# Four DRAM sums and four output tiles for the experts of a fused Mamba-2 and mixture-of-experts layer

### What does this kernel compute?

```python
xn = _layernorm(x)                       # x: 2 x 2048 x 256
out = x + attn(xn) + ffn(xn)

# ffn: 32 experts (and 32 empty ones), 8 of 64 per token, at most 128 tokens per expert
scores = softmax(xn @ w_cls.T);  topk_idx = top_k(scores + bias, 8)
w = scores[topk_idx] / sum * 1.5
buf[e, pos] = xn[token]                  # pos < 128, in order of the tokens
y[e] = (silu(g) * u) @ w_down[e],  g, u = split(buf[e] @ w_gate_up[e])
ffn = sum_k w[k] * y[expert k of token] * (1 + sum of the empty experts' w)

# attn: projection, causal convolution of 4 taps, state-space scan with 64 heads,
# gate, RMS norm, output projection
```

### What was edited?

The experts' outputs go to four sums and four output tiles in turn, so a scatter or a tile waits for the scatter four experts earlier and no longer for the one two earlier. The output tiles are now slices of `t3`, a work tile of the routing stage. The copy of the input to `res_dram` and the clearing of the other sums move from the first stage to the head of the routing stage. After the loop GpSimd issues two DMAs that add the third sum to `res_dram` and the fourth to `odd_dram`; before it adds `odd_dram` to `res_dram` in the first scan, it waits for both.

```diff
 stage_a, SyncE
-                    if q == 0:
-                        sp.dma_start(res_dram[0:TOK, :], hid_rows).then_inc(stores, 16)
-                        sp.dma_start(odd_dram.rearrange("(t p) d -> p t d", p=P),
-                                     zrow[:, 0:HID].unsqueeze(1).to_broadcast([P, NT + 1, HID])).then_inc(stores, 16)
 stage_b_c_d, routing, SyncE
+                sp.dma_start(res_dram[0:TOK, :], hid_rows).then_inc(c_store, 16)
+                for part in (odd_dram, third_dram, fourth_dram):
+                    sp.dma_start(part.rearrange("(t p) d -> p t d", p=P),
+                                 ssq[:, 0:HID].unsqueeze(1).to_broadcast([P, NT + 1, HID])).then_inc(c_store, 16)
                 sp.wait_ge(coef_ok, 1)
...
-                sp.wait_ge(c_store, 16)
+                sp.wait_ge(c_store, 80)
 stage_b_c_d, loop over the experts
-        ye = [sb(f"ye{i}", [P, HID]) for i in range(2)]
+        NY = 4
+        ye = [t3[:, i * HID:(i + 1) * HID] for i in range(NY)]
-        sums = (res_dram, odd_dram)
+        sums = (res_dram, odd_dram, third_dram, fourth_dram)
 GpSimd
-                    pool.wait_ge(scattered[e % NB], 16 * (e // NB + 1))
+                    pool.wait_ge(scattered[e % NY], 16 * (e // NY + 1))
...
-                    if e >= 2:
-                        summed(e - 2)
+                    if e >= NY:
+                        summed(e - NY)
                     pool.wait_ge(ye_ok, e + 1)
-                    pool.indirect_dma_start(sums[e % 2], bass.IndirectOffsetOnAxis(ap=idx[:, e:e + 1], axis=0),
-                                            ye[e % 2][:, :], None, compute_op=ALU.add).then_inc(scattered[e % NB], 16)
+                    pool.indirect_dma_start(sums[e % NY], bass.IndirectOffsetOnAxis(ap=idx[:, e:e + 1], axis=0),
+                                            ye[e % NY], None, compute_op=ALU.add).then_inc(scattered[e % NY], 16)
                     if e + NX - 1 < E:
                         gather(e + NX - 1)
-                summed(E - 2)
-                summed(E - 1)
+                for e in range(E - NY, E):
+                    summed(e)
+                for into, part in ((res_dram, third_dram), (odd_dram, fourth_dram)):
+                    pool.dma_start(into[0:TOK, :], part[0:TOK, :], accum_op=ALU.add, max_dma_last_dim=4 * HID).then_inc(v["halved"], 16)
 VectorE
-                    if e >= 2:
-                        dve.wait_ge(scattered[(e - 2) % NB], 16 * ((e - 2) // NB + 1))
+                    if e >= NY:
+                        dve.wait_ge(scattered[e % NY], 16 * (e // NY))
 scan of the first sequence, GpSimd
+                pool.wait_ge(v["halved"], 32)
                 pool.dma_start(v["res_dram"][0:TOK, :], v["odd_dram"][0:TOK, :], accum_op=ALU.add,
                                max_dma_last_dim=4 * HID).then_inc(v["joined"], 16)
```

More of the change, by code:

```diff
@@ L80, in build @@
         res_dram = nc.dram_tensor("res_dram", [TOK + CAP, HID], F32).ap()
-        odd_dram = nc.dram_tensor("odd_dram", [TOK + CAP, HID], F32).ap()
+        odd_dram, third_dram, fourth_dram = (nc.dram_tensor(n, [TOK + CAP, HID], F32).ap() for n in ("odd_dram", "third_dram", "fourth_dram"))
         acs_dram = nc.dram_tensor("acs_dram", [H, 3, B, L], BF16).ap()
@@ L95, in build @@
         segL = [sb(f"segL{i}", [ROWS, 2, SEG], BF16) for i in range(2)]
-        joined = top.enter_context(signals(nc))("joined")
+        whole = top.enter_context(signals(nc))
+        joined, halved = whole("joined"), whole("halved")
         with ExitStack() as ab:
@@ L114, in stage_a @@
     logit, dtv, cst, par, ssq = v["logit"], v["dtv"], v["cst"], v["par"], v["ssq"]
-    xrow_dram, res_dram, odd_dram, hid_rows = (v[n] for n in ("xrow_dram", "res_dram", "odd_dram", "hid_rows"))
+    xrow_dram, res_dram, hid_rows = (v[n] for n in ("xrow_dram", "res_dram", "hid_rows"))
     W_in, conv_w, conv_b, norm_w, w_cls = v["W_in"], v["conv_w"], v["conv_b"], v["norm_w"], v["w_cls"]
@@ L197, in _ @@
                     sp.dma_start(cbt_dram[b][:, c0:c0 + 4, :], CBT[:, 4 * q:4 * q + 4, :]).then_inc(stores, 16)
-                    if q == 0:
-                        sp.dma_start(res_dram[0:TOK, :], hid_rows).then_inc(stores, 16)
-                        sp.dma_start(odd_dram.rearrange("(t p) d -> p t d", p=P),
-                                     zrow[:, 0:HID].unsqueeze(1).to_broadcast([P, NT + 1, HID])).then_inc(stores, 16)
-                sp.wait_ge(stores, 16 * (4 + NT // LQ + 4 * NQ))
+                sp.wait_ge(stores, 16 * (2 + NT // LQ + 4 * NQ))
             @block.gpsimd
@@ L479, in stage_b_c_d @@
     xrow_dram, w_gate_up, w_down = v["xrow_dram"], v["w_gate_up"], v["w_down"]
-    res_dram, odd_dram = v["res_dram"], v["odd_dram"]
+    res_dram, odd_dram, third_dram, fourth_dram = v["res_dram"], v["odd_dram"], v["third_dram"], v["fourth_dram"]
+    hid_rows, ssq = v["hid_rows"], v["ssq"]
     with ExitStack() as cx:
@@ L777, in stage_b_c_d @@
         actT = [sb(f"actT{i}", [P, CAP]) for i in range(2)]
-        ye = [sb(f"ye{i}", [P, HID]) for i in range(2)]
+        NY = 4
+        ye = [t3[:, i * HID:(i + 1) * HID] for i in range(NY)]
         gathered = [sem(f"gathered{i}") for i in range(NX)]
-        w_in, scattered = ([sem(f"{n}{i}") for i in range(NB)] for n in ("w_in", "scat"))
+        w_in = [sem(f"w_in{i}") for i in range(NB)]
+        scattered = [sem(f"scat{i}") for i in range(NY)]
         xgT_mm, xgT_ok, gu_mm, sg_ok, act_ok, dn_mm, ye_ok = (sem(n) for n in (
             "xgT_mm", "xgT_ok", "gu_mm", "sg_ok", "act_ok", "dn_mm", "ye_ok"))
-        sums = (res_dram, odd_dram)
+        sums = (res_dram, odd_dram, third_dram, fourth_dram)
         T2 = [pre[0], pre[1]]
@@ L894, in _ @@
                     dve.wait_ge(gathered[e % NX], 16 * (e // NX + 1))
-                    if e >= 2:
-                        dve.wait_ge(scattered[(e - 2) % NB], 16 * ((e - 2) // NB + 1))
-                    nc.vector.tensor_scalar(ye[e % 2][:, :], Y2[e % 2][:, :], xg[e % NX][:, HID + e:HID + e + 1], None, ALU.mult).then_inc(ye_ok, 1)
+                    if e >= NY:
+                        dve.wait_ge(scattered[e % NY], 16 * (e // NY))
+                    nc.vector.tensor_scalar(ye[e % NY], Y2[e % 2][:, :], xg[e % NX][:, HID + e:HID + e + 1], None, ALU.mult).then_inc(ye_ok, 1)
 def stage_e(nc, v):
-    ident, ssq, segR, segL, joined, odd_dram = (v[n] for n in ("ident", "ssq", "segR", "segL", "joined", "odd_dram"))
+    ident, ssq, segR, segL, joined, halved, odd_dram = (v[n] for n in ("ident", "ssq", "segR", "segL", "joined", "halved", "odd_dram"))
     grp_dram, acs_dram, res_dram, out_rows = v["grp_dram"], v["acs_dram"], v["res_dram"], v["out_rows"]
```

### What does the profiler show before the change?

The page is one execution under the profiler, slowest core; times in us unless marked ns, Lnnn a source line. Parts: engine busy times, 40 slices in busy tenths (PEclk is TensorE's granted clock), DMA queues, the critical chain, the costliest instruction groups (busy, mean ns, idle before and its releaser), DMA issues. The chain is left out here.

```text
span 3027.7 us, 58673 instructions
## 1 busy us (share of the span) xinstructions
PE 2608.1 (86%) x18173; PEld 2223.8 (73%) x18173; DVE 2537.3 (84%) x4155; ACT 1919.0 (63%) x3436; POOL 2257.4 (75%) x1724
## 2 busy tenths in 40 slices
PE   4408555999999999999999769999999999999997
PEld 3307544888888888887888658888888888888886
DVE  7797315999799989898999869998989799979897
ACT  2301215777677767776777667776777677767775
POOL 3292764888788878887888648887888788878886
PEclk9757787999999999999999979999999999999998
DMA  6401576000000000000000130000000000000001
GB/s 195 180 7 54 148 164 162 18 14 17 15 17 14 17 15 17 14 17 15 16 15 17 46 119 17 14 17 15 17 14 17 14 17 14 17 15 17 14 17 57
DMA packets 99145, 121.82 MB, mean 40 GB/s; under 512 B 13318, under 2 KB 75440, under 8 KB 98224
## 3 DMA queue, kind: packets, MB, share of 16 engines
q1 hardware_dynamic: 82764, 95.51, 9.9%
q0 software_dynamic: 10256, 13.11, 2.6%
q10 hardware_dynamic: 5780, 9.02, 1.0%
HBM read 83.38 MB, written 42.61 MB: 42 GB/s over the span
## 5 line engine op out<-in xcount | busy, mean ns | idle before, releaser
L1424 DVE TENSOR_TENSOR dec<-dec,CBT_e 128x512 f32<-128x512 f32 x516 | 677.2, 1312 | 9.9 <-ACT dec L1313 9.9
L1411 DVE SCALAR_TENSOR_TENSOR conv<-psX,gr,conv 128x256 f32<-128x256 f32 x1560 | 637.1, 476 | 50.8 <-ACT conv L1296 35.2
L1215 POOL TENSOR_TENSOR xdec<-xdt,gr 128x512 f32<-128x512 f32 x258 | 274.6, 1064 | 452.8 <-DVE xdt L1418 420.3
L1572 PEld LDWEIGHTS psYd<-xdt,dec 128*128 128x128 f32 x4096 | 497.1, 195 | 12.9 <-issue 0.3
L1572 PE MATMUL psYd<-xdt,dec 128*128 128x64 f32 x4096 | 494.8, 275 | 0.0
L1313 ACT ACTIVATE dec<-psSeg 128x512 f32<-128x512 f32 x520 | 312.1, 600 | 260.9 <-PE psSeg L1544 259.3
L1233 POOL TENSOR_TENSOR Sp_lo<-S,Sp_hi 128x512 fp32r<-128x512 f32 x240 | 394.3, 1643 | 36.4 <-ACT Sp_hi L1339 36.4
L1219 POOL TENSOR_TENSOR xt<-xt,gr 128x512 f32<-128x512 f32 x258 | 377.0, 1461 | 0.0
L1229 POOL TENSOR_TENSOR y<-y,xt 128x512 f32<-128x512 f32 x256 | 341.1, 1332 | 0.5 <-DVE y L1444 0.5
L1236 POOL TENSOR_TENSOR y<-y,zs 128x512 f32<-128x512 f32 x256 | 335.2, 1309 | 1.3
L1296 ACT ACTIVATE conv<-psX,gr 128x256 f32<-128x256 f32 x520 | 278.1, 561 | 17.0 <-PE psX L1521 15.9
(11 more groups left out here) (255 smaller groups left out, 6477.2 us busy)
## 6 DMA issues: line engine op xcount, KB each, us to landing
wgu<-in_L_ffn_w_gate_up SPq DMA_DIRECT2D x32, 256.0 KB, 3.0
wst<-in_L_attn_W_in ACTq DMA_DIRECT2D x16, 512.0 KB, 3.8
wst<-in_L_attn_W_out SPq DMA_DIRECT2D x16, 512.0 KB, 4.0
wst<-in_L_attn_W_in SPq DMA_DIRECT2D x16, 512.0 KB, 3.8
gr<-grp_dram SPq DMA_DIRECT2D x18, 272.0 KB, 2.8
grp_dram<-grp SPq DMA_DIRECT2D x1, 4352.0 KB, 14.8
odd_dram<-zrow SPq DMA_DIRECT2D x1, 4224.0 KB, 27.0
segL<-acs_dram SPq DMA_DIRECT2D x264, 12.0 KB
```

What stands on the lines that cost most here:

```text
L1215: nc.gpsimd.tensor_tensor(xdec[n % 2][:, :, :], xdt[n % 2][:, :, :], per_head(n, 2), ALU.mult).then_inc(xdec_ok, 1)
L1411: nc.vector.scalar_tensor_tensor(cacc[q % 2][:, j, :], x_bank(G, q, j)[:, k:k + SEG], const(q, j, k), cacc[q % 2][:, j, :], ALU.mult, ALU. ...
L1424: nc.vector.tensor_tensor(d, d, CBT[:, chunk(n), :].unsqueeze(1).to_broadcast([P, HH, P]), ALU.mult).then_inc(m_ok, 1)
L1572: mm = nc.tensor.matmul(psYd[:, h, :], dec[(n // SG) % 2][:, n % SG, h, :], xdt[n % 2][:, h, :], start=True, stop=True)
```

### What were the times without the change?

| | |
|---|---|
| median of 3 runs | 3030.61 us (3028.14 to 3037.4) |
| span of the profiled execution | 3027.7 us |
| its granted TensorE clock, mean | 0.938 |
| busy PE / DVE / POOL / ACT | 86% / 84% / 75% / 63% |
| first stage | 0 to 119 us |
| routing stage | 119 to about 335 us |
| loop over the experts, first to last scatter | 345.5 to 444.9 us |
| loading stage of the first sequence | 453.8 to 477 us |
| first scan begins | 478 us |

### What was expected?

The prediction took GpSimd's issue to bound the experts' loop, and the added transfers to delay the loading stage behind it. Its terms, -6 + 6 + 17 + 6 = +23 us, gave 3053 us, range 3035 to 3076.

### Faster or slower?

The kernel now needs 1.6% more time.

The changed kernel takes 3083.2 us (3079.06 to 3087.65, 4 runs), the kernel before, timed beside it, 3033.86 us (3028.14 to 3037.4). The ratio is 1.0165, with a 95% interval of 1.0151 to 1.0179: some 49 us slower, where +23 us and at most 3076 us were forecast.

The account below looks back on a forecast made before the run.

Parts of the forecast that it names:

- In the loop the output tiles do not bind, GpSimd's issue does.: Experts' loop: GpSimd issues back to back, 3.17 us per expert, so two more tiles and sums give nothing there.
- The last six experts get some 6 us faster, as GpSimd's waits for the output go.: End of the experts' loop, gathers run out: GpSimd waits 1.64 us against 0.30 of plain issue; all such waits about 6 us.
- The clears at the head of the routing stage cost nothing, and their removal from the first stage brings nothing.: Routing and first stages: 16 MB of clears move to where DMA is idle; both the move and the removal count as zero.
- The issue of the two transfers costs 6 us.: Behind the loop: GpSimd issues two 4 MB accumulating transfers before the stage can close; the existing one takes 3.03 us to issue.
- some 55 us of DMA then run into the loading stage: Loading stage: transfers run beside its 7.14 MB of loads; at half speed, the part waited for comes some 17 us later.
- GpSimd stalls 6 us more before its first scan step.: Before the first scan step: GpSimd must see both transfers land and stalls perhaps 6 us more.
- The rival, in which nothing is lost: Loads keep pace, transfers land in time, tail and issue cancel: about 3031 us; chance of within 0.3% 0.10.
- the forecast 17 us: Loading stage: the delay of the loads it waits for, if they run at half speed beside the accumulations.

### Why was the prediction right in direction and wrong in mechanism?

The measured loss is 49 us because the stage that loops over the experts stays open until GpSimd's own two 4 MB accumulating transfers have landed, one after the other. The instruction that waits is GpSimd's DRAIN, which the trace shows for each engine at the end of a stage: it lasts 5.29 us before the change and 29.3 us with one such transfer in flight. In the changed kernel GpSimd holds back the second transfer for 24.9 us, until the first has landed, and its drain then takes 27.5 us. With both left out the kernel takes 3027.9 us beside 3029.34 before (ratio 0.999, 0.9981 to 1.0000); with one of them 3052.21 (1.0065); with both 3083.2 (1.0165). In the profiles one transfer adds 25.0 us between the last scatter and the next stage, two add 51.0.

- *In the loop the output tiles do not bind, GpSimd's issue does.* Right. Two sums and tiles more left the steady pace as it was: a scatter of 1.59 us, a gather of 0.98, 0.30 idle after each. First to last scatter went from 97.9 to 97.4 us; in four variants of the changed kernel, altered only in the transfers behind the loop, it took 91.2 to 96.6.
- *The last six experts get some 6 us faster, as GpSimd's waits for the output go.* Too large. The last six scatter intervals went from 16.4 to 15.5 us; in those four variants they took 11.5 to 15.4, so the gain in the profiles is 1 to 5 us. In the changed kernel VectorE no longer waits for a scatter there, but it waits 1.8 to 2.4 us per expert for ScalarE's gate, and GpSimd for VectorE as before: the wait that was removed had another right behind it. One expert's wait in VectorE's timeline, before and after:

```profile
434.97 0.48 DVE L897 TENSOR_SCALAR ye<-cs,xg 128x256 f32<-128x256 f32 x1 [2.41 <-DMA res_dram<-ye,idx]
```

```profile
437.36 0.29 DVE L893 TENSOR_TENSOR actT<-tot,sg 128x128 f32<-128x128 f32 x1 [2.40 <-ACT sg L883]
```

- *The clears at the head of the routing stage cost nothing, and their removal from the first stage brings nothing.* Right, as far as the sum shows: all that is left of the change without the two transfers is within 0.2% of the kernel before. The first stage ends at 119.5 us before and at 120.2 after.
- *The issue of the two transfers costs 6 us.* The two instructions took 3.02 and 2.89 us as forecast, but the second was held for 24.9 us, to 0.8 us after the first had landed. With both at half size the second followed the first after 1.1 us, so the hold goes with the size of the transfers.
- *"some 55 us of DMA then run into the loading stage", whose loads come 17 us later.* This is the step that failed. The prediction let the stage close once the transfers were issued. The stage closed 2.1 us after the second had landed. No load met them: the first took 5.1 us (5.3 before), and the loading stage 24.6 us (24.3). The 55 us were about right as a duration (27.1 + 26.4); they did not overlap with the next stage as the prediction had them do, they stood in front of it.
- *GpSimd stalls 6 us more before its first scan step.* It had nothing left to wait for, as both had landed 26.7 us before the scan began.
- *The rival, in which nothing is lost: loads keep their pace, and the gain in the last experts and the issue cancel.* The loads did keep their pace, but for the reason that cost the 51 us.

What the forecast assumed, 8 MB in flight across the stage's end, happened only in another kernel: with the same bytes as plain copies from SyncE, which the stage's end does not wait for, the loading stage took 18.5 us longer than before, and the kernel 3047.06 us, 17.7 over the kernel before. That this is near the forecast 17 us is partly luck, as these copies move faster than accumulations and share the loads' queue. The kernel before did not show the wait: its one accumulating transfer is issued at the head of the scan, whose end comes long after the landing, and its loop waits for its scatters by its own semaphores.

The Trainium skill, "DMA: Bandwidth & Descriptors", section "Anatomy of one DMA — SWDGE (gpsimd) path", fits the time of a DMA that GpSimd issues by about 2.0 us and 436,000 bytes per us; from that, 4,194,304 bytes are an estimated 11.6 us. The trace disagrees for accumulation from DRAM into DRAM: 27.1 and 26.4 us. Here the measurement decides, and the time of the one such transfer in the kernel before, 30.3 us under other loads, was the better guide.

The Trainium skill, "DMA: Bandwidth & Descriptors", section "SWDGE vs HWDGE vs iDMA", states that accumulation in a DMA can be issued only by GpSimd, whose descriptors go through rings in SBUF. That GpSimd held back the second large transfer and let two half-sized ones out together would fit a ring of limited room (1.1 us against 27.9 us between the two issues), but no run here shows a ring or its room; that SyncE can't accumulate, no run here shows.

What stays open: whether GpSimd's drain waits for a plain transfer that GpSimd issues as well, since only accumulating ones were in flight there; and what in the size of the transfers, rows or bytes, holds back the second.

### What carries over to other kernels?

Before a long transfer is put at the end of a stage on the assumption that it will run on under the next one, see which engine issues it, and how long that engine's drain at the stage's end lasts: here the end waited for GpSimd's accumulating transfers, though the program itself waits for them only in the first scan, and not for SyncE's plain copies. Splitting a sum to shorten a wait has its price where the parts are joined; compare that price (here 25 us for each part beyond the second) with what the wait really holds up, by what stands right behind it. A wait that shows in a row is not a gain until the next-latest input of the same instruction is known.

### What did the runs show of the hardware?

The accumulating transfers move 4 MB in 26.4 to 27.1 us when nothing else runs, 151 to 155 KB per us, and two of them use the DMA engines no better than one: two of 2 MB issued together needed 26.1 us from the first issue to the last landing. The plain copies of the same 8 MB, issued together, landed within 27.3 us of the first issue although loads came in behind them, about half the time per byte. Addition is not the only difference, so it is not shown to be the cause: the copies went in packets of about 64 KB (32 for 2.10 MB from 445.6 to 450.6 us), the accumulations in packets of about 1 KB (8,800 for 8.91 MB from 440 to 510 us, scatters included).

GpSimd's drain at the end of the stage lasts 5.29 us with nothing of its own in flight, 29.3 us with one 4 MB accumulating transfer in flight, and 28.5 us with two of 2 MB. It ended 1.0 to 2.7 us after the last landing. SyncE's drain took 0.075 us with two 4 MB copies in flight that landed 13 and 26 us later.
